# Expert tiles: eight row buffers instead of three, and one lookup of a tile's slot and weight count on TensorE, one tile ahead

### What does this kernel compute?

```python
E, I, R, TOP_K = 8, 256, 16, 2                      # xf: 2048 rows of 512
router_logits = xf @ gate_weight.T + xf @ (2 * gate_lora_B @ gate_lora_A).T
routing_weights, selected = top_k(softmax(router_logits), TOP_K)   # renormalised
gup = xf @ gate_up_proj[e] + 2 * (xf @ gup_lora_A[e].T) @ gup_lora_B[e].T
gates, h = split(gup, 2)                            # 256 columns each
h = silu(gates) * h
out = h @ down_proj[e] + 2 * (h @ down_lora_A[e].T) @ down_lora_B[e].T
y = sum over the two chosen experts of routing_weight * out
x = x + tanh(g_ffn[1]) * y
```

### What was edited?

The row buffer of the tile loop has eight places instead of three: it is the memory of the normalised rows, which nothing reads once the scatter is done. SyncE loads eight tiles of rows before the loop and then eight ahead of the tile whose result it stores; it reads a tile's place in the list before it waits for the buffer instead of after. TensorE reads the slot and the count of weight loads of tile i+1 together, after the output product of tile i-1 is issued and ahead of the transposes of h of tile i, and keeps them for both products of the tile. Before, it read both ahead of the hidden product and the slot once more ahead of the output product.

```diff
-        x_in = sb("e_x_in", [P, 3, D])
+        x_in = xn[:, :, :, :].rearrange("p s t n -> p (s t) n")
+        XB = 2 * TT
...
-        x_loaded = [Signal(K, f"e_x_loaded{n}", unit=16) for n in range(3)]
+        x_loaded = [Signal(K, f"e_x_loaded{n}", unit=16) for n in range(XB)]
...
             def load_x(i):
-                if i >= 3:
-                    sp.wait_ge(x_turned.sem, x_turned.at(i - 3))
                 at = sp.value_load(plan.row_i[0:1, i:i + 1], min_val=0, max_val=ROWS - P)
-                sp.dma_start(x_in[:, i % 3, :], rows[bass.ds(at, P), :]).then_inc(x_loaded[i % 3].sem, 16)
+                if i >= XB:
+                    sp.wait_ge(x_turned.sem, x_turned.at(i - XB))
+                sp.dma_start(x_in[:, i % XB, :], rows[bass.ds(at, P), :]).then_inc(x_loaded[i % XB].sem, 16)
...
-            for i in range(3):
+            for i in range(XB):
                 load_x(i)
             for i in range(NT):
-                if i + 3 < NT:
-                    load_x(i + 3)
+                if i + XB < NT:
+                    load_x(i + XB)
                 store_y(i)
...
-            def weights(i):
+            def look_up(i):
                 s = pe.value_load(plan.slot_i[0:1, i:i + 1], min_val=0, max_val=SLOTS - 1)
-
+                loads = pe.value_load(plan.loads_i[0:1, i:i + 1], min_val=16, max_val=16 * (E - SLOTS + 1))
+                return s, loads
+
+            def part_of(s):
                 def part(half, c):
                     return w[:, bass.ds(s, 1), half, c, :].rearrange("p s n -> p (s n)")
                 return part
 
-            def hidden(i):
-                loads = pe.value_load(plan.loads_i[0:1, i:i + 1], min_val=16, max_val=16 * (E - SLOTS + 1))
-                part = weights(i)
+            def hidden(i, found):
+                s, loads = found
+                part = part_of(s)
                 pe.wait_ge(w_loaded.sem, loads)
...
-            def output(i):
-                part = weights(i)
+            def output(i, found):
+                part = part_of(found[0])
                 pe.wait_ge(h_lo.sem, h_lo.at(i))
...
             turn_x(0)
+            here = look_up(0)
             for i in range(NT):
                 if i + 1 < NT:
                     turn_x(i + 1)
-                hidden(i)
+                hidden(i, here)
                 if i:
-                    output(i - 1)
+                    output(i - 1, before)
+                before = here
+                if i + 1 < NT:
+                    here = look_up(i + 1)
                 turn_h(i)
-            output(NT - 1)
+            output(NT - 1, before)
```

More of the change, by code:

```diff
@@ L2178, in turn_x @@
             def turn_x(i):
-                pe.wait_ge(x_loaded[i % 3].sem, x_loaded[i % 3].at(i // 3))
+                pe.wait_ge(x_loaded[i % XB].sem, x_loaded[i % XB].at(i // XB))
                 if i >= 2:
@@ L2182, in turn_x @@
                 for k in range(KT):
-                    ins = pe.transpose(p_t[i % 2][:, k * P:(k + 1) * P], x_in[:, i % 3, k * P:(k + 1) * P],
+                    ins = pe.transpose(p_t[i % 2][:, k * P:(k + 1) * P], x_in[:, i % XB, k * P:(k + 1) * P],
                                        K.ident[:, :])
                 ins.then_inc(x_turned.sem, 1)
-            def weights(i):
+            def look_up(i):
                 s = pe.value_load(plan.slot_i[0:1, i:i + 1], min_val=0, max_val=SLOTS - 1)
+                loads = pe.value_load(plan.loads_i[0:1, i:i + 1], min_val=16, max_val=16 * (E - SLOTS + 1))
+                return s, loads
+            def part_of(s):
                 def part(half, c):
```

### What did one profiled run look like?

How to read it: one execution, slowest core, us unless ns; L and a number is a source line. 1 busy time by engine, 2 the same in 40 slices (tenths; PEclk the granted TensorE clock), 3 DMA queues, 4 the chain that set the end, 5 groups by cost and what they waited for, 6 DMA issues and landing times. The chain is left out here.

```text
span 1966.2 us, 27570 instructions
## 1 busy us (share of the span) xinstructions
PE 1604.7 (82%) x8370; PEld 1338.8 (68%) x8370; DVE 1213.2 (62%) x2510; ACT 803.4 (41%) x1685; POOL 405.8 (21%) x338
## 2 busy tenths in 40 slices
PE   5578659999969999999999999999974426786770
PEld 4456547777858888888888888888862315564660
DVE  7677748444357777777777777777768861221224
ACT  4344343334335554555555455555524322221220
POOL 3677802011012002200121012200012310000006
PEclk9798879999979999999999999999986657997895
DMA  3233240000011001010011001000038933424328
GB/s 129 107 128 149 85 134 22 1 0 0 0 54 44 16 7 43 21 43 21 21 43 43 21 5 37 21 21 21 11 95 309 341 147 118 150 77 181 140 76 256
DMA packets 68156, 154.31 MB, mean 78 GB/s; under 512 B 7281, under 2 KB 24049, under 8 KB 65537
## 3 DMA queue, kind: packets, MB, share of 16 engines
q1 hardware_dynamic: 62224, 121.06, 18.1%
q0 software_dynamic: 5872, 32.51, 4.7%
HBM read 94.04 MB, written 59.51 MB: 78 GB/s over the span
## 5 line engine op out<-in xcount | busy, mean ns | idle before, releaser
L1134 POOL TENSOR_TENSOR q_rs<-q_ms,power 128x4 f32<-128x4 f32 x64 | 75.2, 1176 | 710.9 <-DVE q_ms L1251 710.9
L1200 ACT ACTIVATE prob<-p_s,a_bias,q_rs 128x512 f32<-128x512 f32 x256 | 199.0, 778 | 35.9 <-DVE a_bias L1263 35.7
L1208 ACT ACTIVATE pt_hi<-p_t 128x512 fp32r<-128x512 f32 x256 | 152.8, 597 | 67.1 <-PE p_t L1369 67.1
L1256 DVE TENSOR_REDUCE neg_max<-p_s 128x1 f32<-128x512 f32 x256 | 174.2, 680 | 1.7 <-PE p_s L102 1.7
L1277 DVE TENSOR_TENSOR pt_lo<-p_t,pt_hi 128x512 fp32r<-128x512 f32 x256 | 174.3, 681 | 0.8 <-ACT pt_hi L1208 0.8
L1369 PE MATMUL p_t<-ident,prob 128*128 128x128 f32 x1024 | 153.6, 272 | 0.5 <-DVE prob L1272 0.5
L100 PE MATMUL p_o<-pt_hi,v_in 128*128 128x256 f32 x512 | 153.8, 300 | 0.1
L1246 DVE SCALAR_TENSOR_TENSOR q_lo<-p_q,qw,q_hi 128x512 fp32r<-128x512 f32 x64 | 48.0, 750 | 167.7 <-ACT q_sq L1194 167.7
L102 PE MATMUL p_o<-pt_hi,v_in 128*128 128x256 f32 x512 | 143.1, 280 | 0.0
L101 PE MATMUL p_o<-pt_lo,v_in 128*128 128x256 f32 x512 | 142.5, 278 | 0.0
L1369 PEld LDWEIGHTS p_t<-ident,prob 128*128 128x128 f32 x1024 | 122.8, 141 | 19.3 <-DVE prob L1272 1.9
(11 more groups left out here) (291 smaller groups left out, 4183.3 us busy)
## 6 DMA issues: line engine op xcount, KB each, us to landing
expert_weights<-e_w SPq DMA_DIRECT2D x5, 3072.0 KB, 9.9
e_w<-expert_weights POOLq DMA_DIRECT2D x5, 3072.0 KB, 12.8
e_x_in<-expert_rows SPq DMA_DIRECT2D x39, 256.0 KB, 2.7
expert_results<-e_y SPq DMA_DIRECT2D x39, 256.0 KB, 2.0
keys_split<-k_out SPq DMA_DIRECT2D x4, 2048.0 KB, 6.4
values_split<-v_out SPq DMA_DIRECT2D x4, 2048.0 KB, 11.3
k_in<-keys_split SPq DMA_DIRECT2D x16, 512.0 KB, 4.9
v_in<-values_split SPq DMA_DIRECT2D x32, 256.0 KB, 2.9
```

The costliest lines, as they stand in the source:

```text
L1200: act.activation(prob[:, u % 4, :], p_s[u % 4][:, :], ACT.Exp, bias=bias[:, u:u + 1], scale=q_rs[:, u // TT % 2, u % TT:u % TT + 1], accum ...
L1208: act.activation(pt_hi[:, u // 2 % 2, :, (u % 2) * P:(u % 2 + 1) * P], p_t[u % 2][:, :].rearrange("p (t n) -> p t n", t=TT), ACT.Copy).the ...
L1256: dve.tensor_reduce(neg_max[:, u:u + 1], p_s[u % 4][:, :], AX.X, ALU.max, negate=True).then_inc(max_made.sem, 1)
```

### What were the times without the change?

| | |
|---|---|
| median of three runs | 1964.88 us (1964.59 to 1965.8) |
| profiled execution, its own time | 1967.93 us |
| its span | 1966.2 us |
| TensorE busy (matmul) | 1604.7 us, 82% of the span |
| VectorE busy | 1213.2 us, 62% |
| ScalarE busy | 803.4 us, 41% |
| GpSimd busy | 405.8 us, 21% |
| DMA | 154.31 MB, mean 78 GB/s |

### What was expected?

The prediction took TensorE to set the pace in the expert loop. From 1965 us before, -54 (stalls) - 15 (lookups) + 4 (given back) = -65 us gave 1900 us, range 1884 to 1917.

### What happened to the run time?

Change in run time: -4.6%.

The kernel takes 1874.11 us (median of four runs, 1872.63 to 1876.2) against 1965.34 us before (also of four): a ratio of 0.9537, with a 95% interval of 0.952 to 0.9553. The profiled execution spans 1874.3 us against 1966.2. The range, 1884 to 1917 us, lay too high.

A forecast was written before the change was run, and what follows sets the result against it.

The forecast's parts named there:

- The stalls: Expert loop on TensorE: waits for row loads beside weight loads, with the slow-clock restarts, go; about 4 us stay: -54 us.
- eight buffers were needed: SyncE's row loads: eight buffers issue them about six tiles, some 30 us, ahead, longer than a weight load.
- The lookups: TensorE's issue gap before each tile's first matmul: 0.4 of 0.7 us a tile goes, -15 us.
- lower bound: Whole kernel, low end of the range: all of the issue gap gone, 1884 us.
- upper bound: Whole kernel, high end of the range: none of the issue gap gone and 10 us of stalls left, 1917 us.
- The give-back: Expert loop's y stores, three buffers: stores caught by weight loads, last three weight loads close together, +4 us.
- way to a slower kernel: Expert loop: 38.9 us of stalls move to y stores, lookups stand open 0.4 us a tile more: 1980 us; slower 0.03.

### Why was the prediction too careful?

The main cause of the outcome: the loop over the tiles, counted from the first to the last L100 matmul of the hidden product, fell from 278.0 to 185.1 us, by 92.9. Of this 53.9 us came from row loads that no longer arrive late when they meet a 3 MB weight load, and 37.0 us from two register lookups a tile that TensorE's sequencer now makes while output matmuls are still queued. Each was measured alone.

**The stalls: right, in mechanism and size.** The prediction took 54 us for waits for rows beside weight loads and the slow restart behind them. With the eight buffers and the old lookups the loop went from 278.0 to 224.1 us. That the weight loads are to blame is shown by the kernel before with these loads cut from 3 MB to 256 KB and nothing else changed: its loop took 224.9 us. In the trace before, a row load met a weight load as follows (timeline of SyncE and GpSimd; in brackets the idle time before, and what ended it):

```profile
1649.09 0.58 POOL L1954 DMA_DIRECT2D e_w<-expert_weights  x1 [42.67 <-PE e_y L102]
1649.12 0.33 SPq L1904 DMA_DIRECT2D expert_results<-e_y  x1
...
1650.20 0.33 SPq L1900 DMA_DIRECT2D e_x_in<-expert_rows  x1
```

Within 1.1 us of the end of an expert's last tile three DMAs go out: the weight load, the store, and the next row load, which lands 11.88 us later while TensorE has about 4 us of work in hand. TensorE, idle for 7.74 us, then restarts at half its clock, 1.2 of 2.4 GHz (timeline, then windows: the time and the count of PE, PEld, DVE, ACT and POOL, then granted clock, DMA share, GB/s):

```profile
1662.13 1.11 PE L2183 MATMUL e_t<-ident,e_x_in 128*128 128x128 f32 x4 [7.74 <-DMA e_x_in<-expert_rows]
```

```profile
1663.80:1667.00 3.20, 3.17 (x8) 2.50 (x9) 0.69 (x1) 0.08 (x1) 0.00 (x0) 0.50 0.01 3
1670.00:1676.00 6.00, 5.33 (x29) 4.37 (x28) 1.54 (x3) 1.89 (x5) 0.00 (x0) 1.00 0.25 87
```

So of the 53.9 us, 38.9 were the waits themselves, and the tiles right behind the five long ones, at 7.3 to 8.3 us each instead of 5.74, make up most of the rest: 10.9 us. The DMA queues in that kernel's stretch from 1649 to 1663 us (packets, MB, share of 16 engines; q0 is the weights, q1 rows and results):

```profile
q0 software_dynamic: 144, 3.15, 61.7%
q1 hardware_dynamic: 575, 1.05, 20.3%
```

The weights went in 144 packets of 22 KB on average, the rows and results in 575 of 1.8 KB. The Trainium skill, "DMA: Bandwidth & Descriptors", section "Queues, rings and completion order", says that each DMA engine takes turns between queues packet by packet. The trace agrees with that: from 1655 to 1658 us as many packets of one queue as of the other were moved, 1.18 MB of weights against 0.10 MB,

```profile
q0 software_dynamic: 48, 1.18, 107.8%
q1 hardware_dynamic: 48, 0.10, 9.5%
```

and from 1660 to 1663 us, with the weights all but done, 335 small ones:

```profile
q1 hardware_dynamic: 335, 0.59, 51.4%
q0 software_dynamic: 10, 0.02, 2.1%
```

By turns, a small packet waits behind a large one each time, and a row load, though a twelfth of the bytes, lasts nearly as long as the weights, 11.88 against 12.8 us. Not all of it is shown: no run here changed the packet size, no row says why from 1652 to 1654 us only weights were moved, and whether the profile's packets are the unit that the page means stays open.

**That eight buffers were needed: not so.** The prediction, like the change, took more buffers as the remedy for the late issue. With three buffers and the new lookups, the loop took 241.0 us; with the row load of tile i+3 placed ahead of the store of tile i-3 on SyncE instead of that of tile i, and nothing else changed, it took 184.6 us. In the old order a buffer was free about two tiles before its load went out (in the steady part of the kernel before from 1670.78 to 1683.43 us); SyncE was holding the load back in order, behind a store that waited for a result. Eight buffers hide this order; they don't mend it. The change's third edit, SyncE's register read ahead of its wait, is not in the kernel with 184.6 us, so it was not needed either.

**The lookups: right in direction, less than half in size.** This is the term that failed: the prediction gave 0.4 us a tile, 15 us, and the lookups alone took 37.0 us off the loop; a step between tiles fell from 5.74 to 4.77 us, by 0.97. Two errors lie in it. The price was read from an idle row, 26.7 us in 38 gaps, so 0.70 us each. Idle time is counted from the modelled end of the transposes, and the next matmul can start before that end: in the kernel after, it starts at 1760.60 us, 0.24 us ahead of 1760.24 + 0.60. From start to start the price is larger. Before:

```profile
1648.52 0.60 PE L2183 MATMUL e_t<-ident,e_x_in 128*128 128x128 f32 x4
1649.81 0.49 PE L100 MATMUL e_h<-e_w,e_xt_hi 128*128 x1 [0.69 <-issue]
```

And after:

```profile
1760.24 0.60 PE L2184 MATMUL e_t<-ident,m_xn 128*128 128x128 f32 x4
...
1760.60 0.47 PE L100 MATMUL e_h<-e_w,e_xt_hi 128*128 x1
```

From the transposes to the hidden product it was 1.29 us and is 0.36, a difference of 0.93 where the row said 0.69. The Trainium skill, "Perfetto Trace Analysis", section "Tensor Engine Instruction (MATMUL, LD_WEIGHTS)", states that TensorE's end times are estimates, not observations; the overlap of these records agrees. The second error was the guess that queued matmuls cover only part of the two lookups. They cover all: no gap shows in the trace after.

The prediction had the reason right, though. With both lookups made once but left right ahead of the hidden product, the loop was 224.7 us, and with the lookup one tile ahead but behind the wait for the gate, 225.0: nothing was gained either time over the 224.1 us of the buffers alone. Place alone counts, ahead of the wait at which the sequencer stops. The kernel after shows how little work is queued once that wait is over: the gate ends at 1759.27 + 0.43 = 1759.70 us, and the last output matmul starts 0.09 us later.

```profile
1759.27 0.43 DVE L2107 TENSOR_TENSOR e_h<-e_h,e_silu 128x256 f32<-128x256 f32 x1 [1.73 <-ACT e_silu L2009]
...
1759.79 0.40 PE L102 MATMUL e_y<-e_w,e_xt_lo 128*128 x1
```

This term is also why the time fell below the range. Its lower bound, 1884 us, let all of the 26.7 us go, as the most that the lookups could give. (The upper bound, 1917 us, does not come out of the terms that it names: with 54 us gone and 10 us of stalls left it is 1921.)

**The give-back: none.** The prediction added 4 us for stores caught by weight loads. Stores did slow down; from issue to landing, in the kernel before and in the kernel after:

```profile
DMA to landing us min/median/max: 2.0/2.0/8.6
```

```profile
DMA to landing us min/median/max: 2.0/2.3/11.4
```

The slowest, 11.4 us, is still inside the three steps (14.3 us) until its buffer is wanted. The prediction's way to a slower kernel, stalls that move from the row loads to the stores and lookups that stand open ahead of the transposes of h, did not come about: in the kernel after TensorE was busy for 50.00 of the 50.00 us from 1700 to 1750.

Sum: -54 - 15 + 4 was predicted. Measured in the loop were -53.9, -37.0 and another -2.0 for the two together, which fits the waits that a faster step alone had lengthened: with both they are gone too.

### What carries over to other kernels?

Price a gap on TensorE, as here the 0.97 us of two lookups, from start to start between neighbouring steps, not from idle rows, which leave out the overlap of the records. Where a sequencer must read registers, look for the last place ahead of its next semaphore wait at which matmuls are still queued; one tile ahead but behind that wait bought nothing (225.0 us against 224.1). And when a load comes late, look at what its issuing engine waited for before adding buffers: here the order of one load and one store was worth as much as five buffers (loops of 184.6 and 185.1 us).

### What did the runs show of the hardware?

The scatter of the normalised rows ahead of the loop has two lengths. In the chain of waits of the kernel with eight buffers and old lookups both occur:

```profile
1502.62 11.32 DMA expert_rows<-m_xn,rows
...
1546.19 4.75 DMA expert_rows<-m_xn,rows
```

And in that of the kernel with small weight loads, twice the longer one:

```profile
1503.00 11.34 DMA expert_rows<-m_xn,rows
...
1546.62 11.32 DMA expert_rows<-m_xn,rows
```

Each long one moves the start of the loop by about 7 us (1628.8 to 1630.4 us with none, 1637.0 to 1637.4 with one, 1643.1 and 1644.9 with two). This code was the same in all kernels. It may be part of the spread of the kernel before, 1963.97 to 1965.99 us in five runs and 1968.72 to 1981.6 in seven others, but those were not traced one by one, and why the scatter sometimes takes longer stays open.
